# The ternary feed-forward moved into the mixer's program, by quarters of the inner layer and with its second product turned

### What does this kernel compute?

```python
x = _layernorm(x + _L1_attn_ref(...))      # state-space mixer: conv, 16 states x 256 channels, scan over 1024 tokens
def _L1_ffn_ref(x, W1, b1, W2, b2):        # W1: 512x128, W2: 128x512
    def _quantize(W):
        gamma = jnp.mean(jnp.abs(W))
        return jnp.clip(jnp.round(W / (gamma + EPS)), -1.0, 1.0)
    h = jax.nn.relu(jnp.einsum('bsd,fd->bsf', x, _quantize(W1)) + b1)
    return jnp.einsum('bsf,df->bsd', h, _quantize(W2)) + b2
x = _layernorm(x + _L1_ffn_ref(...))
```

### What does the change do?

The ternary part no longer is a program of its own. Its instructions stand in the mixer's, through a class with one method for each piece of work of each engine; its buffers lie over mixer buffers that are dead by then. Weights are quantised while the mixer sets up. Chunks 0 and 1 are transposed and split during the last sequence, their first products stand around the last scans' sums, and chunks 2 and 3 follow between the mixer's last steps. From there a loop over chunks interleaves, quarter by quarter, the second product of chunk i with the first of chunk i+1. The rounding of the hidden values leaves GpSimd: ScalarE writes the rounded part from PSUM (Relu into fp32r), VectorE forms the remainder from PSUM in one instruction. The bias of the first product is a third matmul of 512 columns. The second product has the weights as its stationary side and 512 tokens as its moving side, ScalarE adds the bias, and four transposes turn the result back. Residual and statistics stay on VectorE, the normalising goes to GpSimd in two instructions for each chunk but the last. In the mixer the normalised tokens overwrite `r` instead of going to a buffer `y3`, and the two gatings stand one step later.

```diff
+    def load_weights(self, sp):                  # in the mixer, after load(2)
+        sp.dma_start(self.wr[:, 0, :], self.w1).then_inc(self.w_in, 16)
+        ...
+    def pool_root(self, pool, i):
+        pool.wait_ge(self.ve_ok, i + 1)
+        pool.tensor_tensor(self.rstd[:, i % 2, :], self.ve[:, i % 2, :], self.mhalf[:, :], ALU.pow).then_inc(self.pow_done, 1)
+    def pool_normed(self, pool, i):
+        wide = [P, TILES, P]
+        r = self.r[i % 2]
+        pool.tensor_tensor(r, r, self.mv[:, i % 2, :, 0:1].to_broadcast(wide), ALU.subtract).then_inc(self.mid_ok, 1)
+        ...
+        pool.tensor_tensor(self.y[i % 2], r, self.rstd[:, i % 2, :].unsqueeze(2).to_broadcast(wide), ALU.mult).then_inc(self.y_ok, 1)
+    def act_tokens(self, act, i):
+        act.wait_ge(self.tr_done, i + 1)
+        act.activation(self.xh[i % 2], self.pt, ACT.Copy).then_inc(self.tr_hi, 1)
+    def act_hidden(self, act, i, k):
+        act.wait_ge(self.u_done, self.KC * i + k + 1)
+        act.activation(self.hh[i % 2][k], self.pu[k], ACT.Relu).then_inc(self.hi_ok, 1)
+    def act_down(self, act, i):
+        act.wait_ge(self.z_done, i + 1)
+        act.activation(self.zt[i % 2], self.pz[i % 2], ACT.Identity, bias=self.b2[:, 0:1]).then_inc(self.zt_ok, 1)
+    def pe_up(self, pe, i, k):
+        if i:
+            pe.wait_ge(self.lo_ok, self.KC * (i - 1) + k + 1)
+        cols = slice(k * P, (k + 1) * P)
+        pe.matmul(self.pu[k], self.b1s[:, cols], self.row1[:, :], start=True, stop=False)
+        pe.matmul(self.pu[k], self.wq[:, 0, cols], self.xh[i % 2], start=False, stop=False)
+        pe.matmul(self.pu[k], self.wq[:, 0, cols], self.xl[i % 2], start=False, stop=True).then_inc(self.u_done, 1)
+    def pe_down(self, pe, i, k):
+        pe.wait_ge(self.lo_ok, self.KC * i + k + 1)
+        cols = slice(k * P, (k + 1) * P)
+        pe.matmul(self.pz[i % 2], self.wq[:, 1, cols], self.hh[i % 2][k], start=(k == 0), stop=False)
+        m = pe.matmul(self.pz[i % 2], self.wq[:, 1, cols], self.hl[i % 2][k], start=False, stop=(k == self.KC - 1))
+    def pe_back(self, pe, i):
+        pe.wait_ge(self.zt_ok, i + 1)
+        for t in range(TILES):
+            m = pe.transpose(self.pzb[:, t * P:(t + 1) * P], self.zt[i % 2][:, t * P:(t + 1) * P], self.idf[:, :])
+    def dve_hidden(self, dve, i, k):
+        dve.wait_ge(self.hi_ok, self.KC * i + k + 1)
+        dve.scalar_tensor_tensor(self.hl[i % 2][k], self.pu[k], 0.0, self.hh[i % 2][k].bitcast(F32), ALU.max,
+                                 ALU.subtract).then_inc(self.lo_ok, 1)
...
         @block.sync
+                    if b == BATCH - 1 and k == 4:      # loads of chunks 0 to 3; of 4 and 5 at k == 20
+                        sp.wait_ge(scan_done, STEPS * b)
+                        for i in range(HALVES * 2):
+                            tf.load_tokens(sp, i)
...
         @block.scalar
+                    elif k in (13, 19):                # VectorE: dve_tokens at the same steps
+                        if k == 13:
+                            act.wait_ge(gz_done, HALVES * TOTAL // NS)
+                        tf.act_tokens(act, (k - 13) // 6)
...
         @block.tensor
+                    elif k in (10, 16):
+                        pe.wait_ge(res_ok, HALVES * b)
+                        tf.pe_tokens(pe, (k - 10) // 6)
+            add_up(TOTAL - 2)
+            pe.wait_ge(scan_done, TOTAL)
+            for k in range(tf.KC):
+                tf.pe_up(pe, 0, k)
+            add_up(TOTAL - 1)
+            for k in range(tf.KC):
+                tf.pe_up(pe, 1, k)
             for half in range(HALVES):
                 mix(BATCH - 1, half)
+            pe.wait_ge(res_ok, HALVES * (BATCH - 1) + 1)
+            tf.pe_tokens(pe, 2)
+            for k in range(tf.KC):
+                tf.pe_down(pe, 0, k)
+            tf.pe_tokens(pe, 3)
+            pe.wait_ge(res_ok, HALVES * BATCH)
+            for i in range(1, CHUNKS):
+                for k in range(tf.KC):
+                    tf.pe_down(pe, i, k)
+                    if i + 1 < CHUNKS:
+                        tf.pe_up(pe, i + 1, k)
+                    if k == 1:
+                        tf.pe_back(pe, i - 1)
+                if i + 3 < CHUNKS:
+                    tf.pe_tokens(pe, i + 3)
+            tf.pe_back(pe, CHUNKS - 1)
...
         @block.vector
+            tf.dve_sums(dve)                           # in the setup, before the mixer's first projections
+            tf.dve_bias(dve)
+            tf.dve_quantise(dve, pb[:, 0, 0:2])
...
             last = BATCH - 1
+            for k in range(tf.KC):
+                tf.dve_hidden(dve, 0, k)
             gated(last, 1)
+            for k in range(tf.KC):
+                tf.dve_hidden(dve, 1, k)
             for half in range(HALVES):
                 residual(last, half)
             moments(last)
+            for i in (2, 3):
+                tf.dve_tokens(dve, i)
             normed(last)
+            for i in range(1, CHUNKS):
+                for k in range(tf.KC):
+                    if k == 2:
+                        tf.dve_residual(dve, i - 1)
+                    if k == 3:
+                        tf.dve_stats(dve, i - 1)
+                    if i + 1 < CHUNKS:
+                        tf.dve_hidden(dve, i + 1, k)
+                tf.dve_moments(dve, i - 1)
+                if i + 3 < CHUNKS:
+                    tf.dve_tokens(dve, i + 3)
+                tf.dve_variance(dve, i - 1)
+            ...
```

More of the change, by code:

```diff
@@ L1072, in _ @@
             norm2(CHUNKS - 1)
[L1075 to L1080, removed]
-        self.wr = sb("t_wr", [2, HID])
[L1083 to L1092, removed]
@@ L1095, in state_space, with __init__, sb, sem @@
-def state_space(nc, y_d, w_proj, taps, conv, w_x, w_dt, a_log, w_out, sel, ident, z_d, following):
+class Ternary:
+    KC = HID // P
+    LAST = CHUNKS - 1
+    def __init__(self, nc, ctx, w1, w2, b1, b2, z_d, out):
+        def sb(name, columns, dt=F32, rows=P):
+            return ctx.enter_context(nc.sbuf_tensor(name, [rows, *columns], dt))
+        def sem(name):
+            return ctx.enter_context(nc.semaphore(name))
+        self.w1, self.w2, self.b1, self.b2_d, self.z_d, self.out = w1, w2, b1, b2, z_d, out
+        self.wr = sb("t_wr", [2, HID])
+        self.wq = sb("t_wq", [2, HID], F32R)
+        self.b2 = sb("t_b2", [1])
+        self.b1s = sb("t_b1s", [HID], F32R, 2 * 32)
+        self.row1 = sb("t_row1", [BANK], F32R, 2 * 32)
+        self.ones = sb("t_ones", [P])
+        self.asum = sb("t_asum", [2])
+        self.th = sb("t_th", [2, 2])
+        self.mhalf = sb("t_mhalf", [TILES])
+        self.st = sb("t_st", [TILES, 6])
+        self.mv = sb("t_mv", [2, TILES, 2])
+        self.ve = sb("t_ve", [2, TILES])
+        self.rstd = sb("t_rstd", [2, TILES])
+        self.held = sem("t_held")
+        self.w_in = sem("t_w_in")
+        self.b_in = sem("t_b_in")
+        self.set_ok = sem("t_set_ok")
+        self.q_sum = sem("t_q_sum")
+        self.q_dve = sem("t_q_dve")
+        self.b1_hi = sem("t_b1_hi")
+        self.b1_lo = sem("t_b1_lo")
+        self.xt_in = [sem(f"t_xt_in{i}") for i in range(CHUNKS)]
+        self.tr_done = sem("t_tr_done")
+        self.tr_hi = sem("t_tr_hi")
+        self.tr_lo = sem("t_tr_lo")
+        self.u_done = sem("t_u_done")
+        self.hi_ok = sem("t_hi_ok")
+        self.lo_ok = sem("t_lo_ok")
+        self.z_done = sem("t_z_done")
+        self.zt_ok = sem("t_zt_ok")
+        self.bt_done = sem("t_bt_done")
+        self.r_ok = sem("t_r_ok")
+        self.st_ok = sem("t_st_ok")
+        self.mv_ok = sem("t_mv_ok")
+        self.ve_ok = sem("t_ve_ok")
+        self.pow_done = sem("t_pow_done")
+        self.mid_ok = sem("t_mid_ok")
+        self.y_ok = sem("t_y_ok")
+        self.y_last = sem("t_y_last")
+        self.y_out = [sem(f"t_y_out{i}") for i in range(2)]
+    def place(self, idf, below, b1_raw, b1_hi_raw, xt, xh, xl, hh, hl, zt, r, y, pu, pt, pz, pzb):
+        self.idf, self.below, self.b1_raw, self.b1_hi_raw = idf, below, b1_raw, b1_hi_raw
+        self.xt, self.xh, self.xl, self.hh, self.hl, self.zt, self.r, self.y = xt, xh, xl, hh, hl, zt, r, y
+        self.pu, self.pt, self.pz, self.pzb = pu, pt, pz, pzb
+    def load_weights(self, sp):
+        sp.dma_start(self.wr[:, 0, :], self.w1).then_inc(self.w_in, 16)
+        sp.dma_start(self.wr[:, 1, :], self.w2).then_inc(self.w_in, 16)
+        sp.dma_start(self.b2[:, :], self.b2_d).then_inc(self.b_in, 16)
+        for lo in (0, 32):
+            sp.dma_start(self.b1_raw[lo:lo + 1, :], self.b1).then_inc(self.b_in, 16)
+    def load_tokens(self, sp, i):
+        sp.dma_start(self.xt[i], self.z_d[i]).then_inc(self.xt_in[i], 16)
+    def store(self, sp, i):
+        if i < self.LAST:
+            sp.wait_ge(self.y_ok, i + 1)
+        else:
+            sp.wait_ge(self.y_last, 1)
+        sp.dma_start(self.out[i], self.y[i % 2]).then_inc(self.y_out[i % 2], 16)
+    def stored(self, sp):
+        for s in range(2):
```

(173 more changed lines are left out.)

301 lines of the change are left out of this document (31 added, 270 removed).

### Where does the old version spend its time?

The page is one execution under the profiler, slowest core; times in us unless marked ns, Lnnn a source line. Parts: engine busy times, 40 slices in busy tenths (PEclk is TensorE's granted clock), DMA queues, the critical chain, the costliest instruction groups (busy, mean ns, idle before and its releaser), DMA issues. The chain is left out here.

```text
span 2135.1 us, 32092 instructions
## 1 busy us (share of the span) xinstructions
PE 1920.7 (90%) x10866; PEld 1150.7 (54%) x10866; DVE 1387.5 (65%) x1732; ACT 934.3 (44%) x1136; POOL 1290.2 (60%) x847
## 2 busy tenths in 40 slices
PE   6999999999999999999978999995697988876757
PEld 3555555555555555555537888774343534443347
DVE  5656566665666656666534444442599999999875
ACT  2454554545545454544532322332646464452231
POOL 2767777777777777777762222321368778687552
PEclk9999999999999999999988999997799999998976
DMA  2211010111101011010202112102244434434210
GB/s 93 95 45 48 31 44 29 44 37 42 44 29 44 34 44 44 29 44 29 74 21 71 70 49 92 55 5 94 80 149 148 142 135 136 140 132 146 99 59 30
DMA packets 49430, 148.35 MB, mean 69 GB/s; under 512 B 6305, under 2 KB 7329, under 8 KB 47969
## 3 DMA queue, kind: packets, MB, share of 16 engines
q1 hardware_dynamic: 49376, 147.68, 20.0%
HBM read 124.33 MB, written 23.33 MB: 69 GB/s over the span
## 5 line engine op out<-in xcount | busy, mean ns | idle before, releaser
L315 POOL TENSOR_TENSOR a_acc<-a_acc,a_e 128x1024 f32<-128x1024 f32 (+3 forms) x256 | 502.4, 1963 | 88.4 <-ACT a_e L373 76.4
L373 ACT ACTIVATE a_e<-a_ps 128x1024 f32<-128x1024 f32 (+3 forms) x384 | 346.2, 919 | 338.9 <-PE a_ps L489 184.8
L1307 POOL TENSOR_TENSOR m_hc<-m_hs,m_cs 128x1024 f32<-128x1024 f32 x128 | 302.1, 2368 | 164.4 <-DVE m_hs L1645 125.2
L504 PE MATMUL a_po<-a_e,a_v 128*64 128x512 f32 (+3 forms) x1536 | 334.6, 549 | 0.7 <-ACT a_e L373 0.5
L1645 DVE TENSOR_TENSOR_SCAN m_hs<-m_pa,m_pb 128x1024 f32<-128x1024 f32 x128 | 292.5, 2285 | 9.9 <-issue 3.6
L315 POOL TENSOR_TENSOR a_acc<-a_e 128x1024 f32<-128x1024 f32 x64 | 153.4, 2396 | 226.6 <-ACT a_e L373 226.6
L575 DVE TENSOR_REDUCE a_part<-a_ps 128x2 f32<-128x1024 f32 (+3 forms) x256 | 252.3, 1018 | 55.0 <-PE a_ps L458 54.9
L1530 PE MATMUL m_py<-m_hc,m_idf 128*128 128x512 f32 x512 | 244.2, 600 | 1.5 <-POOL m_hc L1307 1.5
L1334 ACT ACTIVATE m_pa<-m_dt,m_av 128x1024 f32<-128x1024 f32 x128 | 144.8, 1147 | 159.8 <-DVE m_hs L1645 159.4
L504 PEld LDWEIGHTS a_po<-a_e,a_v 128*64 128x64 f32 x1536 | 95.9, 136 | 166.9 <-issue 109.9
L1518 PE MATMUL m_pb<-m_xs,m_sl 128*128 128x512 f32 x256 | 103.3, 487 | 86.7 <-DVE m_hs L1645 86.3
(11 more groups left out here) (200 smaller groups left out, 3451.4 us busy)
## 6 DMA issues: line engine op xcount, KB each, us to landing
m_cs<-readout_rows SPq DMA_DIRECT2D x128, 512.0 KB, 3.7
a_xb<-in_xT SPq DMA_DIRECT2D x32, 512.0 KB, 4.0
attended<-a_ots SPq DMA_DIRECT2D x64, 256.0 KB, 2.0
f_ot<-attended SPq DMA_DIRECT2D x8, 2048.0 KB, 8.0
a_w<-in_wpk SPq DMA_DIRECT2D x32, 257.0 KB, 2.7
a_e<-in_xT SPq DMA_DIRECT2D x4, 512.0 KB, 7.9
f_xt<-in_x_tok SPq DMA_DIRECT2D x8, 256.0 KB, 7.8
f_raw<-in_w_hid SPq DMA_DIRECT2D x2, 1024.0 KB, 9.2
```

Of the source, the lines that this page charges most:

```text
L315: pool.tensor_tensor(acc[:, c, :, lo:BANK], before[:, :, lo:BANK], e[:, slot, :, lo:BANK], ALU.add).then_inc(add_done, 1)
L373: act.activation(e[:, slot, :, lo:BANK], ps[:, at, :, lo:BANK], ACT.Exp).then_inc(s_free, 1)
L504: m = pe.matmul(po[h * DK:(h + 1) * DK, lo:BANK], v[:, slot, j, h * DK:(h + 1) * DK], e[:, exp_no(0, c, j) % ESLOTS, h, lo:BANK], start=(j ...
L1307: pool.tensor_tensor(hc[:, s % HC, :], hs[:, s % HS, :], cs[:, s % CS, :], ALU.mult).then_inc(hc_done, 1)
```

### How long did it take before?

| What | Value |
| --- | --- |
| median of 3 runs | 2133.48 us |
| profiled execution, its time / its span | 2136.91 us / 2135.1 us |
| last scan of the mixer begins | 2015.00 us |
| first instruction of the ternary part | 2036.55 us |
| TensorE busy, whole span | 1920.7 us (90%) |
| VectorE busy, 2.0 to 2.05 ms / 2.05 to 2.1 ms | 35.13 of 50 us / 32.04 of 50 us |
| granted clock, the same two stretches | 0.83 / 0.73 |
| 512-column matmuls of the first product in the chain, each | 0.23 us, and 0.43 us in other places |
| transposes at the head of a chunk, each | 0.25 us at 2039 us |

### What happened to the run time?

Faster: a run takes 2.4% less time than it did.

The kernel after takes 2084.2 us (median of six runs, 2078.06 to 2085.92), the kernel before in the same series 2134.16 us. The ratio over all these runs is 0.9759 with a 95% interval of 0.9743 to 0.9776; by the medians it is 50 us less.

A forecast was written before the change was run, and what follows sets the result against it. The prediction took VectorE to pace the loop at 6 us a chunk. Normalising ends near 2040; 37 us of loop reach 2077, chain 8 and store 2.5 reach 2087.5, about 3 for half clock and handoffs give 2091 us, range 2078 to 2106.

The forecast's parts named there:

- The main cause: Ternary part behind the mixer: no steady pipeline before; the change removes the border and overlaps neighbouring chunks; whole kernel 42 us less.
- The stretches it read in the kernel before: Ternary part before: TensorE makes a second product alone while VectorE is mostly idle, then waits itself; nearly 100 us in all.
- 2 us more on VectorE in the mixer: In the mixer: two token splits and some setup add 2 us of VectorE work.
- VectorE sets the pace: In the new loop over chunks: VectorE is the limit, about 5.8 us a chunk, taken as 6 us.
- The 5.5 us for TensorE: New loop, per chunk: 12 first-product matmuls, 8 second-product matmuls, 8 transposes; about 5.5 us at full clock, 10.4 at half.
- The 5.8 us for VectorE: New loop, per chunk: four remainders of 0.75 us, residual and split 0.69 each, statistics 0.9, moments and variance 0.5.
- About 5 us more between last scan and normalising: Mixer's tail: two chunks' remainders add about 5 us, some filling waits; normalising ends near 2040 us.
- The loop from the normalising on: Loop over chunks: four rounds of 6 us, two of 5.3 and a last of 2.2 make 37 us, to 2077.
- The last chunk's chain and store: End of kernel: chain from second product to scaling adds 8 us, its store 2.5, to 2087.5 us.
- The 3 us for half clock and handoffs: Added to the sum: about 3 us for stretches at half clock and handoffs, giving 2091 us.
- The other side: Tail at half clock: seven rounds of 10.4 us, to 2124; setup and mixer waits another 12, giving 2136; slower 0.02.

### Why the sum of the prediction came out right, and two of its terms wrong

The forecast was 2091 us, between 2078 and 2106, and 2084.2 was measured. The direction and the main cause were right, but two terms failed, in opposite directions. Against its sum the mixer's last normalising ended 8.2 us early (2032.2 us, where its terms give 2040.4), the loop over chunks took 2.5 us more, the last chunk's chain 1.1 us more, and an allowance of 3 us was not needed. That the total came so close owes something to luck.

**The main cause: right.** The kernel is faster mainly because TensorE, which behind the mixer used to wait and to run at half clock, now has the work of neighbouring chunks without a gap. The prediction said that the ternary part before was no steady pipeline, and that overlapping neighbouring chunks and dropping the border would give most. Behind the mixer's last normalising the kernel before took 101.7 us, with TensorE busy for 67.97 of them at a mean granted clock of 0.68; after the change it is 51.1 us, and TensorE is busy in all of the loop's 39.5 us at 1.00. From the end of the mixer's last scan to the end of the kernel it was 117.8 us and is 73.5, 44.3 us less. With the first products of chunks 0 and 1 moved back behind the mixer's last normalising that stretch is 16.5 us longer (the kernel 14.8 us); with the second product alone turned back, 6.0 us longer (the kernel 5.7 us). Some 22 us are left for the steady loop over chunks and what else fell away with the border. No run took the loop alone back, so this share is a remainder and not measured. In the kernel before, issuing the last loads early shortened the same stretch by 12.2 us (the kernel by 10.6), and in the new loop TensorE waits for no load, so a part of the 22 us may be that. These single differences need not add up, since each changes what the others meet.

**The stretches it read in the kernel before: one misread, and the late load not named.** It said that TensorE makes a second product alone while VectorE is mostly idle, and then waits. Of its two stretches that holds for 2083 to 2097 us, where VectorE is busy for 2.31 of 14 us; in the other, 2060 to 2068 us, VectorE is busy for 7.14 of 8. Neither shows TensorE waiting. It waited in between, for 9.34 us until 2080.91 us, and made the next second product at a clock of 0.50. The reason was not named: the loads of the last two chunks stood behind the first round's stores on the same queue, and so behind its scaling.

**"2 us more on VectorE in the mixer": wrong in sign.** The mixer's last scan came 7.5 us earlier. The diff moves two gatings of each sequence by one step, and the sum has no term for it. VectorE had waited 1.4 us ahead of each for TensorE's last sum, and VectorE is the engine that paces the mixer. With the gatings alone put back the waits return (8.6 us before six of them), the steps from the first scan to the last take 494.9 us instead of 486.6, and the kernel takes 2092.17 us. The same stretch took 493.1 us before the change. So the rest of the change cost 1.9 us there, about the 2 us that were forecast, and what failed is the term that was missing: 8.4 us for the gatings. The early quantising cost nothing that shows: the first scan starts at 1520.98 us, against 1521.94 before, and this start differs by 4 us between executions that do the same up to there.

**"VectorE sets the pace", 6 us a chunk: wrong.** TensorE sets it, at 7.06 us. The 5.5 us for TensorE counted each 512-column matmul with 0.23 us, which does not hold around the 64-row bias matmul: there the starts are 0.33, 0.42 and 0.33 us apart. With the bias operands widened to 128 rows the five matmuls of a quarter are 0.23 us apart, a chunk takes 5.52 us and the kernel 2071.27 us. The 5.8 us for VectorE was a sum of durations, with 0.75 us for remainders that last 0.69. Its operations of 0.70 us start every 0.60 us; without the bias matmul, when VectorE is busy for 29.93 of 30 us, a chunk takes 4.69 us. TensorE's size was too low and VectorE's too high, so that the wrong engine came out as the limit.

The Trainium skill, "TensorE: Matmul & The Clock Gate", section "LDWEIGHTS (loading the stationary operand)", says that a weight load's time goes by its columns and not by its rows. The trace agrees for the load itself: on average 183 ns with 64 rows and 186 to 190 ns with 128. It is the place of the load that changes. The 64-row load starts together with its own matmul, and so does the 128-row load right behind it, while the other 128-row loads of a quarter start 0.2 us ahead of theirs. With 128 rows throughout, all five do. Why the load isn't made ahead there, no run shows.

**The tail.** "About 5 us more between last scan and normalising" was 6.3 (22.4 us instead of 16.1). The loop from the normalising on was put at 37 us and took 39.5: the slower pace of 7.06 us was partly made up, because chunk 2's first products began at 2029.18 us, ahead of the end of the normalising. The last chunk's chain and store, put at 10.5, took 11.6 us. The 3 us for half clock and handoffs weren't needed; the clock stayed at 1.00 up to the last chain.

**The other side.** The strongest way to a slower kernel had TensorE at half clock for the whole tail. With the first products of chunks 0 and 1 moved behind the mixer's normalising the clock did fall to 0.50 for 14.4 us, after 6.57 us without a matmul; in the kernel after it did not fall, since these first products fill that gap.

What stays open: how the 50 us split between the steady loop and the higher clock. In the kernel before, the second product of round 2 took 14 us at a clock of 0.50 where 64 matmuls of 0.11 us would take 7, but no run held the clock and changed nothing else.

### What carries over to other kernels?

Look for one-step moves in a diff as carefully as for its headline: on the engine that sets the pace, a wait of 1.4 us that comes back seven times (8.4 us) was worth more than a whole reformulated product (6.0 us). Sum an engine's work from start to start, not from durations, and check the spacing around every instruction whose shape differs from its neighbours. When loads and stores share a queue, ask of each load which store stands ahead of it.

### What did the runs show of the hardware?

Mixing matmuls of 64 and 128 rows costs 0.39 us for each 64-row one in this loop: a quarter of five takes 1.55 us instead of 1.16, and a whole chunk 7.06 instead of 5.52. Padding the rows with zeros took the cost away here.

VectorE's operations on 128x512 tiles overlap by 0.10 us in these traces: 0.70 us long, 0.60 us from start to start, where no wait stands between them.

With the first products of chunks 0 and 1 kept apart, TensorE's granted clock stood at 0.50, its lower level of 1.2 GHz, for the 14.4 us behind 6.57 us of idle time, although TensorE was busy for 14.39 of them; in the kernel after, with no such gap, it stayed at 1.00, the level of 2.4 GHz.
